# Context a step later, norms in another bank, scores in 64x32 tiles over 96 keys

## The diff under test

The context of a tile is made one step later, between the scores and the probability transposes; the norms go from bank 6 to bank 7; a fourth value buffer is added, and the waits follow. A score matmul takes 32 queries and only the 96 keys that can count for them; for the first window of an even tile these lie in two pieces of the ring of keys.

```diff
+        def key_blocks(p, w, e):
+            at, key = HALF * e, WIN * ((2 * p + w - 1) % 4) + HALF * e
+            if p or w:
+                return [(at, 3 * HALF, key)]
+            return [(at, WIN - at, key), (WIN, (1 + e) * HALF, 0)]
...
-                for w in range(2):
+                for c in range(4):
+                    w, e = divmod(c, 2)
                     for r in range(2):
-                        h = slice(DH * r, DH * (r + 1))
-                        other = int(w != r)
-                        pe.matmul(SC[r][WIN * w:WIN * (w + 1), :], ident_bf[h, h],
-                                  bc(masks[h, first, other:other + 1, :], (WIN, 4, P)),
-                                  start=True, stop=False, skip_group_check=True)
+                        pe.matmul(SC[r][HALF * c:HALF * (c + 1), :],
+                                  ident_bf[DH * r:DH * (r + 1), DH * r + HALF * e:DH * r + HALF * (e + 1)],
+                                  bc(masks[DH * r:DH * (r + 1), int(first and not w):int(first and not w) + 1, :],
+                                     (WIN, 4, P)), start=True, stop=False, skip_group_check=True)
...
                 for hb in range(4):
-                    for w in range(2):
-                        ka = K_SLOT[(p, 0)]
-                        kb = K_SLOT[(p, 1)] if w else K_SLOT[(1 - p, 1)]
-                        for r in range(2):
-                            last = pe.matmul(
-                                SC[r][WIN * w:WIN * (w + 1), hb * P:(hb + 1) * P],
-                                qT[DH * r:DH * (r + 1), hb, WIN * w:WIN * (w + 1)],
-                                kT[DH * r:DH * (r + 1), hb, ka:kb + 1:kb - ka, :],
-                                start=False, stop=True, skip_group_check=True)
+                    for piece in range(2):
+                        for c in range(4):
+                            w, e = divmod(c, 2)
+                            for at, wide, key in key_blocks(t % 2, w, e)[piece:piece + 1]:
+                                for r in range(2):
+                                    last = pe.matmul(
+                                        SC[r][HALF * c:HALF * (c + 1), hb * P + at:hb * P + at + wide],
+                                        qT[DH * r:DH * (r + 1), hb, HALF * c:HALF * (c + 1)],
+                                        ring[DH * r:DH * (r + 1), hb, key:key + wide],
+                                        start=False, stop=True, skip_group_check=True)
...
             def out_project(i, k):
...
+                if norm_at(m, k) is not None:
+                    pe.wait_ge(s_vare, norm_at(m, k)[0] + 1)
+                if norm_at(m, k - 1) is not None:
+                    pe.wait_ge(s_yn, norm_at(m, k - 1)[0] + 1)
...
             # the step on TensorE
-                if norm_at(m, k) is not None:
-                    center_chunk(k)
                 if norm_at(m, k - 1) is not None:
                     spread_chunk(k - 1)
                 if live(k - 1):
                     values(k - 1)
+                if norm_at(m, k) is not None:
+                    center_chunk(k)
                 if live(k - 2):
                     scores(k - 2, k)
+                if live(k - 4):
+                    context(k - 4, k)
                 if live(k - 3):
                     prob_transposes(k - 3)
...
                 if live(k - 4):
                     out_project(k - 4, k)
-                if live(k - 3):
+                if k == STEPS - 1:
                     context(k - 3, k)
...
             # the step on ScalarE
+                if live(k - 1):
+                    value_copy(k - 1)
                 if norm_at(m, k) is not None:
-                    norm_square(act, n, OB, norm_dst(outer))
-                if live(k - 1):
-                    value_copy(k - 1)
+                    norm_square(act, n, OT, norm_dst(outer))
                 if live(k):
                     square(k, QB, 0, s_rq, s_sqq)
                     square(k, KB, INNER, s_rk, s_sqk)
+                if live(k - 4):
+                    context_copy(k - 4)
                 if live(k - 3):
                     prob_copy(k - 3, 0, TK, s_p0, s_ep0)
                     prob_copy(k - 3, 1, TQ, s_p1, s_ep1)
                 if live(k - 2):
                     exponent(k - 2)
-                if live(k - 3):
+                if k == STEPS - 1:
                     context_copy(k - 3)
```

More of the change, by code:

```diff
@@ L24 @@
 WIN = 64
+HALF = WIN // 2
 DEPTH = 2
@@ L41 @@
 NPAR = 10
-INITS = 11
+INITS = 12
 DIN, NS = 2 * D, 16
@@ L93, in build @@
         ident_bf = sb("ident_bf", [P, P], BF16)
-        masks = sb("masks", [P, 2, 2, P], BF16)
+        masks = sb("masks", [P, 2, P], BF16)
         par = sb("par", [P, DEPTH, NPAR])
@@ L105, in build @@
         kT = vk[:, 0:1024].rearrange("p (j s c) -> p j s c", j=4, s=4)
-        v, vmix = ([vk[:, at + INNER * i:at + INNER * (i + 1)].rearrange("p (h d) -> p h d", h=H) for i in range(3)]
+        vmix, v = ([vk[:, at + INNER * i:at + INNER * (i + 1)].rearrange("p (h d) -> p h d", h=H) for i in range(3)]
                    for at in (1024, 1024 + 3 * INNER))
@@ L196, in build @@
         pT = take(2, 4, P)
+        v.append(take(H, DH))
         take = carver(XS_AT, XT_AT)
@@ L205, in build @@
             "p (t a d) -> p t a d", t=SEQ_TILES, a=2)
-        raw_m = gel[:, 2, :].rearrange("p (a b) -> p a b", a=4)
+        raw_m = gel[:, 2, 0:2 * P].rearrange("p (a b) -> p a b", a=2)
         qks = y[:, 0:DEPTH * 2 * DH].rearrange("p (l a d) -> p l a d", l=DEPTH, a=2)
@@ L326, in build @@
         s_out = sem("s_out")
-        K_SLOT = {(0, 0): 0, (1, 0): 1, (1, 1): 2, (0, 1): 3}
+        def key_blocks(p, w, e):
[3 more added lines that the diff above has]
+            return [(at, WIN - at, key), (WIN, (1 + e) * HALF, 0)]
         def xcols(x, c):
@@ L514, in scores @@
                     pe.wait_ge(s_hid, FB * (c0 + c) + 2)
-                first = int(s % SEQ_TILES != 0)
-                for w in range(2):
+                first = int(s % SEQ_TILES == 0)
+                for c in range(4):
+                    w, e = divmod(c, 2)
                     for r in range(2):
-                        h = slice(DH * r, DH * (r + 1))
-                        other = int(w != r)
-                        pe.matmul(SC[r][WIN * w:WIN * (w + 1), :], ident_bf[h, h],
-                                  bc(masks[h, first, other:other + 1, :], (WIN, 4, P)),
-                                  start=True, stop=False, skip_group_check=True)
+                        pe.matmul(SC[r][HALF * c:HALF * (c + 1), :],
+                                  ident_bf[DH * r:DH * (r + 1), DH * r + HALF * e:DH * r + HALF * (e + 1)],
+                                  bc(masks[DH * r:DH * (r + 1), int(first and not w):int(first and not w) + 1, :],
+                                     (WIN, 4, P)), start=True, stop=False, skip_group_check=True)
@@ L523, in scores @@
                 pe.wait_ge(s_eq, t + 1)
                 pe.wait_ge(s_ek, t + 1)
-                p = t % 2
+                ring = kT.rearrange("p j s c -> p j (s c)")
                 for hb in range(4):
-                    for w in range(2):
-                        ka = K_SLOT[(p, 0)]
-                        kb = K_SLOT[(p, 1)] if w else K_SLOT[(1 - p, 1)]
-                        for r in range(2):
-                            last = pe.matmul(
-                                SC[r][WIN * w:WIN * (w + 1), hb * P:(hb + 1) * P],
-                                qT[DH * r:DH * (r + 1), hb, WIN * w:WIN * (w + 1)],
-                                kT[DH * r:DH * (r + 1), hb, ka:kb + 1:kb - ka, :],
-                                start=False, stop=True, skip_group_check=True)
+                    for piece in range(2):
[8 more added lines that the diff above has]
+                                        start=False, stop=True, skip_group_check=True)
@@ L564, in context @@
                     pe.wait_ge(s_eo, t)
-                if norm_at(m, k) is not None:
-                    pe.wait_ge(s_vare, norm_at(m, k)[0] + 1)
-                if norm_at(m, k - 1) is not None:
-                    pe.wait_ge(s_yn, norm_at(m, k - 1)[0] + 1)
+                if downs_at(k - 1) is not None:
+                    pe.wait_ge(s_fin, c0 + downs_at(k - 1) + 1)
                 if downs_at(k) is not None:
-                    pe.wait_ge(s_fin, c0 + downs_at(k) + 1)
+                    pe.wait_ge(s_hid, FB * (c0 + downs_at(k)) + FB)
                 for j in range(4):
@@ L573, in context @@
                         h = 2 * j + r
-                        for w, vv in ((0, vmix[t % 3]), (1, v[t % 3])):
+                        for w, vv in ((0, vmix[t % 3]), (1, v[t % 4])):
                             last = pe.matmul(OB[DH * r:DH * (r + 1), j * P + WIN * w:j * P + WIN * (w + 1)],
@@ L597, in center_chunk @@
                 n, outer, c = norm_at(m, k)
-                if done(k - 4):
-                    pe.wait_ge(s_eo, t0 + done(k - 4))
```

(45 more changed lines are left out.)

## The program it belongs to

```python
x = x + 0.5 * ffn(layernorm(x), ...)      # first macaron: 2 layers
x = x + ssm(layernorm(x), ...)            # the stage in the middle
x = x + 0.5 * ffn(layernorm(x), ...)      # second macaron: 2 layers

# one layer, x: 2 x 1024 tokens x 128, 8 heads of 64, windows of 64 tokens
h = shift_token(x); q, k, v = split(h @ wqkv)
q, k = rotary_xpos(l2norm(q) * qs, l2norm(k) * ksc)
sim = q @ [k of the window before, k of the window].T
mask = (i < j) | (i > j + WINDOW) | (j == -1)     # 65 keys of 128 stay
x = x + (softmax(where(mask, -max, sim)) @ v) @ wo
h = layernorm(shift_token(x)) @ w1 + b1
x = x + (a * gelu(g)) @ w2 + b2
```

## Where the time went without the edit

| | |
|---|---|
| median of 3 runs | 900.84 us (893.63 to 901.37) |
| profiled execution | 900.52 us, span 898.6 us |
| TensorE busy, of the span | 817.5 us, 91% |
| VectorE, ScalarE, GpSimd busy | 624.9, 586.5, 507.9 us |
| TensorE busy from 55 to 395 us (first macaron) | 321.66 of 340 us |
| TensorE busy from 545 to 870 us (second macaron) | 314.11 of 325 us |
| mean granted TensorE clock | 0.979 of full |

### Its profile

How to read it: one execution, slowest core, us unless ns; L and a number is a source line. 1 busy time by engine, 2 the same in 40 slices (tenths; PEclk the granted TensorE clock), 3 DMA queues, 4 the chain that set the end, 5 groups by cost and what they waited for, 6 DMA issues and landing times. The chain is left out here.

```text
span 898.6 us, 22946 instructions
## 1 busy us (share of the span) xinstructions
PE 817.5 (91%) x8866; PEld 542.1 (60%) x8866; DVE 624.9 (70%) x1230; ACT 586.5 (65%) x1749; POOL 507.9 (57%) x239
## 2 busy tenths in 40 slices
PE   4789999999999998988989958999999999999986
PEld 2366656666666666744568625766666666666652
DVE  3799878879998988627153347786776768687532
ACT  1477888787878786614531228877778777878750
POOL 4878848585867676101000058885868676676600
PEclk9999999999999999999989989999999999999998
DMA  6233311111121111046475411121211212121110
GB/s 211 54 81 95 131 36 38 37 36 43 31 48 25 37 25 39 10 113 163 123 219 157 165 36 43 42 47 27 49 33 41 48 25 49 25 49 25 37 37 23
DMA packets 55841, 57.31 MB, mean 64 GB/s; under 512 B 5387, under 2 KB 40629, under 8 KB 55349
## 3 DMA queue, kind: packets, MB, share of 16 engines
q1 hardware_dynamic: 55732, 55.84, 23.7%
HBM read 27.25 MB, written 3.41 MB: 34 GB/s over the span
## 5 line engine op out<-in xcount | busy, mean ns | idle before, releaser
L1036 POOL TENSOR_TENSOR arena<-arena 128x1024 f32<-128x1024 f32 x64 | 151.0, 2360 | 141.8 <-DVE arena L881 140.9
L1043 POOL TENSOR_TENSOR rn<-smax,exp_half 128x16 f32<-128x16 f32 x64 | 187.5, 2930 | 20.3 <-DVE smax L920 18.0
L800 ACT ACTIVATE arena<-bank,mx 128x128 f32<-128x128 f32 x512 | 180.2, 397 | 1.5 <-DVE mx L890 1.5
L374 POOL TENSOR_TENSOR rstd<-vare,exp_half 128x4 f32<-128x4 f32 x28 | 29.4, 1053 | 204.7 <-DVE vare L368 204.7
L1051 POOL TENSOR_TENSOR arena<-arena,rn 128x1024 f32<-128x1024 f32 x64 | 128.9, 2014 | 5.0
L800 ACT ACTIVATION_READ_ACCUMULATOR arena<-bank,mx 128x1 f32 x512 | 122.3, 239 | 0.0
L890 DVE TENSOR_REDUCE mx<-bank 128x4 f32<-128x512 f32 x128 | 82.1, 683 | 25.4 <-PE bank L531 23.6
L879 DVE TENSOR_TENSOR arena<-bank,arena 128x512 f32<-128x512 f32 x128 | 87.4, 683 | 14.4 <-PE bank L475 13.5
L902 DVE TENSOR_TENSOR arena<-arena,rsum 128x512 f32<-128x512 f32 x128 | 94.2, 777 | 2.2
L418 PE MATMUL bank<-arena,w 128*128 128x512 f32 (+1 forms) x192 | 91.6, 624 | 2.5 <-DVE xa L385 0.9
L575 PE MATMUL bank<-arena,vk 128*64 128x64 f32 x2048 | 76.5, 227 | 14.0 <-ACT arena L772 8.2
(11 more groups left out here) (171 smaller groups left out, 1495.0 us busy)
## 6 DMA issues: line engine op xcount, KB each, us to landing
vk<-vk SPq DMA_DIRECT2D x128, 128.0 KB, 2.3
arena<-kpad SPq DMA_DIRECT2D x32, 512.0 KB, 7.0
arena<-xa SPq DMA_DIRECT2D x32, 128.0 KB, 2.3
arena<-xb SPq DMA_DIRECT2D x32, 128.0 KB, 2.3
arena<-in_wqkv SPq DMA_DIRECT2D x4, 768.0 KB, 5.0
rotd<-arena SPq DMA_DIRECT2D x1, 2048.0 KB, 7.8
arena<-rotd SPq DMA_DIRECT2D x2, 1024.0 KB, 8.2
x_main<-in_x SPq DMA_DIRECT2D x4, 256.0 KB, 4.1
```

Of the source, the lines that this page charges most:

```text
L800: last = act.activation(prob[:, r, j, :], SC[r][:, j * P:(j + 1) * P], ACT.Exp, bias=mx[:, 4 * r + j:4 * r + j + 1], accum_out=esum[:, t % ...
L1036: pool.tensor_tensor(t1[t % 2], t1[t % 2], t2[t % 2], ALU.add).then_inc(s_add, 1)
L1043: pool.tensor_tensor(rn[:, :], smax[:, t % 2, :], exp_half[:, :], ALU.pow).then_inc(s_rn, 1)
```

## Expected

The prediction took TensorE to bound the kernel in the two attention stages: 901 - 6 (context waits) - 5 (context tiling) - 4 (value buffers, centring) + 4 (variance wait) = 890 us, range 872 to 908.

## Measured

Change in run time: +7.6%.

The changed kernel takes 967.83 us (median of 4 runs, 966.28 to 968.59) against 900.77 us before: a ratio of 1.0757, with a 95% interval of 1.0726 to 1.0789. It is 67 us slower, far outside the range.

A forecast was written before the change was run, and what follows sets the result against it.

The forecast's parts named there:

- The sum is TensorE's work plus the idle time in front of it: In the two attention stages, the time was taken as TensorE's work per token tile plus idle time before it.
- The moved context frees 6 of 8 us of waits: Context, formerly last in the step, waited 8.2 us for probability copies; one step later, 6 us of the 8 go.
- The context between two narrow tilings saves 0.08 us a step, 5 us: Context following the scores, one narrow tiling after another instead of between two full ones: a guessed gain of 5 us.
- The variance wait gives back 4 us, 0.2 us in each of 22 chunks: Norms: the projection waits for the variance right behind its matmuls, no longer covering that wait; a loss of 4 us.
- Four value buffers and the moved centring take away 4 us of waits: The four value buffers and the moved centring together were to remove perhaps 4 us of waits.
- The scores gain nothing: Score matmuls: 0.78 us odd, 1.16 us even tile, 0.97 us average as before; uncertainty 6 us either way.
- The strongest way to a slower kernel: the narrow tiles overlap no better than four: Scores: if eight narrow tiles overlap like four, a 96-column pair costs 20 ns; 20 us more, ending at 910 us.

## Afterwards

### Why the prediction was wrong

The forecast was 890 us, and the kernel took 967.83 us. The main cause is a meeting of two multiplies that the diff does not touch. VectorE's multiply of the probabilities (0.69 us) and GpSimd's multiply of q and k (1.9 us) did not run side by side: VectorE's, when it came second, lasted 2.07 to 2.43 us and ended 0.55 us after GpSimd's, in 31 of 128 multiplies after the change and 7 before. The moved context makes the exponentials, and with them VectorE's multiply, about 0.5 us late against GpSimd's (in a step of the second macaron, 2.55 instead of 2.00 us behind the instruction that sets off GpSimd's), so the mean of that multiply went from 777 to 1087 ns and its total from 94.2 to 133.9 us. One added wait that lets GpSimd's multiply start only behind VectorE's brought the changed kernel from 967.83 to 915.32 us. In the kernel before, an unused ScalarE copy of 0.6 us ahead of the exponentials was enough to lose 44 us (943.33 us), and the same added wait took all of it back (899.59 us).

The Trainium skill's page "SBUF — State Buffer", section "Who interferes with whom", says that a VectorE instruction with two inputs in SBUF contends with a GpSimd instruction that reads SBUF. That one side then blocks for the whole of the other's instruction, the Trainium skill says there of VectorE's 2-port modes, and not in so many words of such a multiply. The trace agrees with the contention and shows the whole block for these two: a pair of VectorE's takes 3.00 us instead of 1.29 when GpSimd's 2.00 us fall on the second.

Point by point:

- *The sum is TensorE's work plus the idle time in front of it.* The step that failed is the idle time: the forecast counted only the waits that the edit itself moves, and took the times at which the other engines deliver as given. But VectorE's multiply waits for ScalarE's exponentials and runs close to GpSimd's multiply: before the change, in a step at 718 us, the second of VectorE's pair started only 0.4 us ahead of GpSimd's. TensorE's idle time rose from 81.1 to 126.7 us.
- *The moved context frees 6 of 8 us of waits.* It did end the wait in front of the context: no wait of the context for ScalarE is left. But the projection now needs the copy of that context in the same step, behind squares that wait for VectorE: 20.8 us of new waits, 3.9 us once the multiplies were kept apart. The forecast followed the context's operands and not its result. With the context put back and the rest of the change kept, the kernel took 922.4 us, and the multiply's mean was 790 ns: the move is the trigger.
- *The context between two narrow tilings saves 0.08 us a step, 5 us.* This was a guess, and the context itself does not show it: from start to start it took 1.13 us (743.02 to 744.15) against 1.10 before (221.89 to 222.99).

```profile
222.99 0.66 PE L498 MATMUL bank<-consts,arena 128*128 128x128 f32 x4
```

- *The variance wait gives back 4 us, 0.2 us in each of 22 chunks.* Too small: it took 20.5 us, in 16 waits. With the multiplies kept apart it is 5.8 us. With the context put back it is still 16.5 us, although the multiplies ahead of it are seldom caught. So the term depends on how far VectorE stands behind TensorE when the variance is ready, and the late multiply is one way to be behind, not the only one.
- *Four value buffers and the moved centring take away 4 us of waits.* No run takes them alone. The values' own wait, for the query copy, rose from 2.2 to 11.7 us.
- *The scores gain nothing.* Right: 1.02 us a tile against a forecast of 0.97. With the old tiles in the changed kernel the time was 963.35 us in a single run, so they bear at most a few of the 67 us. The page "TensorEngine Tiling (Array Packing)" of the Trainium skill lists 64x32 as eight independent tiles (section "Tiling Modes"); 64 pairs of 96 columns in 0.90 us, 14 ns a pair against 30 before, fit that, but no run here shows eight at work at once.
- *The strongest way to a slower kernel: the narrow tiles overlap no better than four.* It didn't happen (14 ns a pair, not the 20 that it needed); the way that did was not on the list.

Most of the growth of TensorE's busy time (21.9 us) is its clock, by an estimate. Behind a wait of 1.72 us for the variance, the stretch from 207.24 to 210.21 us was granted 0.58 of full speed, so most of it ran at the lower of the two levels, 1.2 GHz. Not every wait has this behind it: after one of 1.34 us, the stretch from 737 to 748 us was granted the full 2.4 GHz.

```profile
205.84 1.60 PE L602 MATMUL bank<-arena,wo 128*128 128x128 f32 x8 [1.72 <-DVE vare L375]
```

```profile
core 0: us, PE busy (x) PEld busy (x) DVE busy (x) ACT busy (x) POOL busy (x), PEclk, DMA share, GB/s
...
207.24:210.21 2.97, 2.97 (x12) 2.23 (x12) 2.69 (x5) 1.92 (x7) 2.89 (x2) 0.58 0.03 6
...
737.00:748.00 11.00, 10.86 (x150) 7.52 (x150) 7.59 (x16) 8.47 (x33) 9.66 (x5) 1.00 0.12 27
```

The mean granted clock fell from 0.979 to 0.960. The estimate takes what lacks to full speed over the whole span, idle time included: 0.040 x 966.1 - 0.021 x 898.6 = 20 us, near the 21.9 us. With the multiplies kept apart the clock was 0.987.

Left open: the 16 us that stay with the multiplies kept apart. The trace shows 24.2 us of waits for ScalarE there (values 13.1, up projections 11.1; 2.2 and none before the change), but no run took them away alone. Nor was the added wait tried alone in the kernel before. It is not settled either how much of the exponentials' delay is the context copy ahead of them on ScalarE and how much the context ahead of the probability transposes on TensorE: with the copy between the squares, the time was 954.95 us, and VectorE idled 27.7 us in front of its sum of squares, a new delay that hides the answer.

### What to carry to other kernels

Before an operation is moved in one engine's order, look for what its result and its copy push back on the others, and above all for two elementwise operations on VectorE and GpSimd that run close together without touching: a margin of some tenths of a microsecond is a property of the old schedule, not of the kernel. When the mean of an instruction that nobody edited grows while its median stays, look whether something catches it: here its longest instance beside the other engine's timeline said by what. Ordering the two explicitly costs one wait, and here it was worth 52 us.

### What the runs showed of the hardware

The block works in both orders. VectorE's multiply, when second, lasted 2.07 us or more and ended 0.55 us after GpSimd's. GpSimd's multiply, when second, lasts longer too: in the kernel before, one that began at 719.35 us, 0.29 us before VectorE's pair ended (718.35 + 1.29 us), took 2.05 us, and one that met nothing took 1.90 us (727.70, last row below).

Not every overlap of the two engines blocks. GpSimd's power of 128x16 ran from 737.87 to 740.77 us in the changed kernel, and VectorE's two multiplies, which started 1.5 us into it, took their usual 1.29 us:

```profile
737.87 2.90 POOL L1059 TENSOR_TENSOR rn<-smax,exp_half 128x16 f32<-128x16 f32 x1
```

```profile
739.35 1.29 DVE L918 TENSOR_TENSOR arena<-arena,rsum 128x512 f32<-128x512 f32 x2
```

In that kernel 52 of VectorE's 128 multiplies overlapped with the power, and none of them was long. So VectorE's multiply is blocked by GpSimd's 128x1024 multiply and not by its power. The power reads SBUF too, and the sentence on two inputs on the Trainium skill's page "SBUF — State Buffer" (section "Who interferes with whom") makes no exception for it; here the measurement decides, and why it is so, no run shows.

And VectorE's multiplies with one input in PSUM are not caught: in the run with the added wait GpSimd's multiply falls beside them (727.70 to 729.60 us), one that starts inside it takes 0.68 us, and their mean is 683 ns:

```profile
L895 DVE TENSOR_TENSOR arena<-bank,arena 128x512 f32<-128x512 f32 x128 | 87.4, 683 | 6.4 <-PE bank L482 5.1 <-PE bank L485 0.7
```

```profile
728.70 0.68 DVE L895 TENSOR_TENSOR arena<-bank,arena 128x512 f32<-128x512 f32 x1
```

```profile
727.70 1.90 POOL L1068 TENSOR_TENSOR arena<-arena,rn 128x1024 f32<-128x1024 f32 x1 [1.72 <-DVE arena L918]
```
